# Transposing the normalised activations on TensorE, and running the q, k and v projections one after the other, in an eight-core attention and feed-forward layer

## The chip, the cores and the metric

The kernel runs on the 8 cores of one Trainium2 chip. Every core takes one of the eight sequences of the batch and the same weights; the cores exchange nothing. The metric is the device time in microseconds (us) of the slowest core. Times of single instructions come from one profiled execution, recorded on its slowest core.

## What is computed

For each sequence `x` (2048 tokens by 2048 features) the reference does, in float32:

```python
xn = (x - mean(x)) / sqrt(var(x) + 1e-5)
q, k, v = split(xn @ Wq), split(xn @ Wk), split(xn @ Wv)     # 16 heads of 128
q, k = rope(q), rope(k)                                      # two halves of a head, cos and sin
beta = clip(sigmoid(xn @ Wg + bg), 0.8, 0.9995)
phi_q, phi_k = elu(q) + 1, elu(k) + 1
# per head and token t: S = S*beta_t + phi_k_t (x) v_t ; z = z*beta_t + phi_k_t
#                       y_t = (phi_q_t . S) / (phi_q_t . z + 1e-6)
s = y @ Wo + bo
g = silu(W_down(silu(W_gate(xn)) * W_up(xn)))                # weights from int32 codes and scales
out = x + s * g
```

`rope` of a head is `[xe*c - xo*s, xe*s + xo*c]` for its halves `xe`, `xo` of 64.

## The kernel before

The program is a list of operations with buffers that they read and write. A helper class, `Prog`, puts each operation in the stream of its engine in the order of the Python code, and adds a semaphore wait for every hazard between declared buffers: a reader waits for the last writer, and a writer waits for the last writer and for all readers since. So an operation that declares a read it does not need makes the next writer of that buffer wait for it. Engines run their streams strictly in order. `P.barrier()` makes every engine wait for everything before it. DMAs are issued in the streams too: `sp` is SyncE's queue, `se` ScalarE's (ACT), `ge` GpSimd's (POOL).

There are four stretches.

**Layernorm stage (lines 404 to 455).** Ahead of it stand six preparation jobs that unpack feed-forward weights (DVE work in line 346), and the loads of the gate matrix `wgb` and of the first q and k weight blocks into `ws0` and `ws1` (32 DMAs on POOL's queue, line 386). Then a loop runs over 16 token tiles `m` of 128 tokens. A pass loads `x` (line 415, 1 MB, issued in ACT's stream), sums it on DVE (417), squares and sums it on ACT (419), makes mean and variance on DVE (422 to 433), takes the root on ACT (437), and writes the normalised bf16 tile `xnb` on DVE (439, 441). The load of pass `m+1` is issued in ACT's stream right behind the root of pass `m`. The tile is stored to the DRAM tensor `xn_sp` (446, POOL's queue). After every fourth pass 16 transposing DMAs on SyncE's queue (450) read 512 tokens back into `xnT`, the transposed activations in SBUF, a feature block `k` of 128 on the partitions and the tokens in the free dimension. A barrier follows (456).

**Projection stage (lines 458 to 675).** First the decay factors `beta` of the first half of the tokens (`emit_beta_half`, `_chunk`, `_tail`). Then for each of four column blocks `nb` of 512 columns (four heads): for each `m` a q block and a k block in turn (`qk_block`), and then 16 v blocks. The second half of the beta work stands ahead of the sixth q block of `nb = 0`. A q or k block is 16 accumulating matmuls of 128x512 on PE, and then, in this order of the streams:

- ACT copies the PSUM bank to `qf` (579), and writes the two halves of `qf` swapped into `swp` (584, 587);
- DVE multiplies `qf` by the cosines into `tmp` (590);
- POOL multiplies `swp` by the signed sines (595);
- DVE adds them (601) and takes the minimum with 0 into `mnb` (604), ACT takes the exponential (607), DVE adds the positive part (609) and scales by a decay vector into the bf16 buffer `ob` (619), which SyncE stores (627);
- in a k block POOL also makes the second, rescaled k (635), stored too (641).

q uses PSUM banks 0 to 2 and k banks 3 to 5; v uses `m % 6`. A v block is 16 matmuls (661), one ACT copy into `ob` (669), which has two buffers here, and a store (672). The v weights are loaded into the buffers `raws` (551), at the top of `nb`; the q and k weights of `nb+1` are issued behind the last k block. All weight loads are 16 DMAs of 128x512 on POOL's queue for each block, in POOL's stream. A barrier follows.

**Recurrence stage and output stage (lines 679 to 1099).** The chunked recurrence mixed with the gate and up matmuls, then the output projection and the down matmuls. The change does not touch them.

## Time and profile before

| | us |
|---|---|
| median of 2 runs | 4965.28 |
| the 2 runs | 4919.13 and 5011.43 |
| the profiled execution, its own time | 4914.65 |
| its span, slowest core (core 6) | 4913.1 |
| spans of the eight cores | 4810.3 to 4913.1 |
| layernorm stage and what stands ahead, to the first matmul of the projection stage | 397.9 |
| projection stage, to the barrier | 398 to 1462 |

| engine | busy us in the span | share |
|---|---|---|
| PE (TensorE matmul) | 3227.4 | 66% |
| DVE (VectorE) | 1041.4 | 21% |
| ACT (ScalarE) | 612.5 | 12% |
| POOL (GpSimd) | 694.9 | 14% |

The timeline of a trace lists instructions in the order of their starts: start in us from the span's start, duration, engine, line, operation, `output<-inputs` with shapes, and in brackets how long the engine stood idle before it and what released it. `x16` means 16 instructions in one row. An engine name with a `q` behind it is its queue issuing a DMA. The view of windows gives the busy time of each engine in a stretch, with the number of instructions and the clock granted to TensorE (1.00 is 2.4 GHz). The view of groups (by form) gives for each line and operation the busy time and the mean duration in ns.

### The profile page before, as it was taken

The numbers are of one execution on the slowest core, as the hardware profiler recorded it, in microseconds if no ns is written. First come the engines' busy times: TensorE is split into PE (matmuls) and PEld (weight loads), VectorE is DVE, ScalarE is ACT, GpSimd is POOL, SyncE is SP. The second block draws the span as 40 slices with busy tenths as digits, with TensorE's granted clock in tenths as the row PEclk, the third lists the DMA queues.
The fourth block names the chain that finished last, engine by engine and source line by source line (L and its number), as shares of the span: only waits on it lengthen the run. The fifth ranks groups of instructions, "written<-read, shape, count | busy, mean of one in ns | idle before, by whom it ended". The sixth has DMA issues, their size and how long they took to land.

```text
span 4913.1 us, 44147 instructions; the slowest of 8 cores (4810.3 to 4913.1 us)
## 1 busy us (share of the span) xinstructions
PE 3227.4 (66%) x15056; PEld 1487.5 (30%) x15056; DVE 1041.4 (21%) x1702; ACT 612.5 (12%) x1149; POOL 694.9 (14%) x721
## 2 busy tenths in 40 slices
PE   0004568677761778885879878886525888538888
PEld 0002223233320333332334434443412333213333
DVE  1233535353630111111111111111300000000000
ACT  0111123232320111110111111110100000000000
POOL 0101244434420000000000000000010000100000
PEclk9998789898985889987889989897557899868898
DMA  7872041414129544436354354245384444664343
GB/s 151 178 172 48 21 79 43 83 38 88 36 52 184 117 108 97 109 86 135 81 106 101 78 129 100 73 100 112 103 140 106 129 124 123 133 127 115 114 128 94
DMA packets 698811, 508.55 MB, mean 104 GB/s; under 512 B 428000, under 2 KB 630752, under 8 KB 692448
## 3 DMA queue, kind: packets, MB, share of 16 engines
q0 software_dynamic: 69360, 181.49, 17.7%
q1 hardware_dynamic: 459760, 162.73, 15.4%
q10 hardware_dynamic: 169472, 161.52, 12.6%
q8 instruction: 124, 2.03, 0.2%
q14 instruction: 95, 0.78, 0.1%
HBM read 337.83 MB, written 176.16 MB: 105 GB/s over the span
## 4 chain that ended last, share of the span: by engine, by line
PE 43%; DMA 19%; DVE 9%; SPq 9%; issue 7%; POOL 7%; ACT 5%; ACTq 1%; DVEq 0%; POOLq 0%
PE pb L739 11%; PE pb L747 10%; PE pb L1065 10%; SPq L1011 6%; PE pb L990 5%; POOL swp L595 4%; DMA raws<-wqg 4%; DMA raws<-wqu 4%; DMA v_sp<-ob 3%; DMA yTm<-yt_sp 2%; PE pb L863 2%; DVE tmp L601 2%; DMA xb<-x 2%; DMA raws<-wqd 1%; SPq L785 1%
## 5 line engine op out<-in xcount | busy, mean ns | idle before, releaser
L739 PE MATMUL pb<-xnT,wgT 128*128 128x512 bf16 x2816 | 719.8, 414 | 99.0 <-DVE Am L812 69.6
L747 PE MATMUL pb<-xnT,wuT 128*128 128x512 bf16 x2816 | 657.7, 388 | 109.7 <-DVE gub L760 87.3
L1065 PE MATMUL pb<-wdT,guTm 128*128 128x512 bf16 x2464 | 534.1, 379 | 0.0
L570 PE MATMUL pb<-ws,xnT 128*128 128x512 bf16 x1920 | 453.9, 397 | 111.4 <-ACT qf L579 109.9
L739 PEld LDWEIGHTS pb<-xnT,wgT 128*128 128x128 bf16 x2816 | 285.0, 105 | 463.3 <-issue 217.1
L747 PEld LDWEIGHTS pb<-xnT,wuT 128*128 128x128 bf16 x2816 | 279.8, 100 | 460.5 <-issue 142.9
L990 PE MATMUL pb<-wos,yTm 128*128 128x512 bf16 x960 | 276.2, 459 | 171.4 <-DMA yTm<-yt_sp 171.4
L1065 PEld LDWEIGHTS pb<-wdT,guTm 128*128 128x128 bf16 x2464 | 241.0, 98 | 290.8
L570 PEld LDWEIGHTS pb<-ws,xnT 128*128 128x128 bf16 x1920 | 190.6, 101 | 373.6 <-issue 178.4
L470 PE MATMUL pb<-xnT,wgb 128*16 128x512 bf16 x64 | 17.9, 442 | 423.6 <-DMA xnT<-xn_sp 397.9
L661 PE MATMUL pb<-raws,xnT 128*128 128x512 bf16 x1024 | 227.5, 386 | 95.9 <-ACT qf L579 95.9
L756 POOL TENSOR_TENSOR gub<-upsb,gsb 128x512 bf16<-128x512 bf16 x88 | 101.3, 1152 | 1245.4 <-ACT upsb L753 1245.3
L595 POOL TENSOR_TENSOR swp<-swp,ssgn 128x512 f32<-128x512 f32 x128 | 213.0, 1664 | 356.1 <-ACT swp L587 356.1
L1078 POOL TENSOR_TENSOR gtl<-gtl,xtl 128x512 f32<-128x512 f32 x64 | 80.8, 1263 | 1175.2 <-DVE gtl L1075 785.0
L744 ACT ACTIVATE gsb<-pb 128x512 bf16<-128x512 f32 x176 | 105.1, 597 | 1039.3 <-PE pb L739 777.8
L990 PEld LDWEIGHTS pb<-wos,yTm 128*128 128x128 bf16 x960 | 107.0, 114 | 340.6 <-issue 271.3
L1075 DVE TENSOR_TENSOR gtl<-gtl,stl 128x512 f32<-128x512 f32 x64 | 45.2, 707 | 755.0 <-ACT gtl L1072 520.2
L1072 ACT ACTIVATE gtl<-pb 128x512 f32<-128x512 f32 x64 | 38.2, 597 | 1280.1 <-PE pb L1065 355.3
L760 DVE SCALAR_TENSOR_TENSOR gub<-pb,gsb 128x512 bf16<-128x512 f32 x88 | 60.8, 691 | 618.8 <-PE pb L846 236.0
L1055 PE MATMUL pb<-wdT,guTm 128*128 128x512 bf16 x352 | 95.2, 437 | 140.6 <-DMA wdT<-wd_sp 140.0
L590 DVE TENSOR_TENSOR tmp<-qf,cosb 128x512 f32<-128x512 f32 x128 | 139.8, 1092 | 167.3 <-ACT qf L579 167.3
L661 PEld LDWEIGHTS pb<-raws,xnT 128*128 128x128 bf16 x1024 | 101.2, 99 | 222.2 <-issue 106.1
(110 smaller groups left out, 2338.0 us busy)
## 6 DMA issues: line engine op xcount, KB each, us to landing
guTm<-gu_sp ACTq DMA_DIRECT2D x64, 704.0 KB, 9.1
raws<-wqg POOLq DMA_DIRECT2D x11, 2048.0 KB, 19.4
wg_sp<-raws POOLq DMA_DIRECT2D x11, 2048.0 KB, 7.7
raws<-wqu POOLq DMA_DIRECT2D x11, 2048.0 KB, 16.6
wu_sp<-raws POOLq DMA_DIRECT2D x11, 2048.0 KB, 7.8
gu_sp<-gub ACTq DMA_DIRECT2D x176, 128.0 KB, 2.2
raws<-wqd POOLq DMA_DIRECT2D x16, 1408.0 KB, 12.3
wd_sp<-raws POOLq DMA_DIRECT2D x16, 1408.0 KB, 5.7
```

The source lines that it names most:

```text
L570: P.mm_group([(lambda e, k=k, m=m, sl=sl, pbank=pbank: e.matmul(pb[pbank][:, 0:512], xnT[:, k * L + m * 128:k * L + (m + 1) * 128], wslot[ ...
L590: P.op("ve", lambda e, pq4=pq4, m=m, t1_=t1_: e.tensor_tensor(t1_[:].rearrange("p (h x j) -> p h x j", h=4, x=2), pq4, cosb[:, m * 64:(m + ...
L595: P.op("ge", lambda e, m=m, swp_=swp_: e.tensor_tensor(swp_[:].rearrange("p (h j) -> p h j", h=4), swp_[:].rearrange("p (h j) -> p h j", h=4),
L601: P.op("ve", lambda e, t1_=t1_, swp_=swp_: e.tensor_tensor(t1_[:], t1_[:], swp_[:], ALU.add), reads=[tmp1B[pp], swpB[pp]], writes=[tmp1B[pp]])
L661: P.mm_group([(lambda e, k=k, m=m, vs=vs, pbank=pbank: e.matmul(pb[pbank][:, 0:512], xnT[:, k * L + m * 128:k * L + (m + 1) * 128], raws[v ...
L739: P.mm_group([(lambda e, k=k, t=t, tb=tb, sl=sl: e.matmul(pb[6][:, 0:512], wgT[sl][:, k * FS + t * 128:k * FS + (t + 1) * 128], xnT[:, k * ...
L744: P.op("se", lambda e, ii=ii: e.activation(gsb[ii][:], pb[6][:, 0:512], AF.Silu), reads=[pbB[6]], writes=[gsbB[ii]])
L747: P.mm_group([(lambda e, k=k, t=t, tb=tb, sl=sl: e.matmul(pb[7][:, 0:512], wuT[sl][:, k * FS + t * 128:k * FS + (t + 1) * 128], xnT[:, k * ...
L756: P.op("ge", lambda e, ii=ii: e.tensor_tensor(gub[ii][:], upsb[ii][:], gsb[ii][:], ALU.mult), reads=[upsbB[ii], gsbB[ii]], writes=[gubB[ii]])
L990: P.mm_group([(lambda e, k=k, msl=msl, sl=sl, pbank=pbank: e.matmul(pb[pbank][:, 0:512], yTm[msl][:, k * 128:(k + 1) * 128], woslot[sl][:, ...
L1011: (lambda e, kh=kh, n2=n2, j=j: e.dma_start(wdT[j][:, kh * DDS:(kh + 1) * DDS], wd_sp[n2 * DDS:(n2 + 1) * DDS, kh * 128:(kh + 1) * 128], t ...
L1065: e.matmul(pb[pbank][:, 0:DDS], guTm[msl][:, kh * 256 + mi * 128:kh * 256 + (mi + 1) * 128], wdT[j][:, kh * DDS:(kh + 1) * DDS], start=(kh ...
```

## The change

It does three things.

1. **Layernorm stage.** The store to `xn_sp` and the 64 transposing DMAs are gone. In their place each pass has, in two halves of 8 feature blocks: 8 transposes on PE of a 128x128 bf16 block into one PSUM bank `pbt` ([128, 1024] bf16), and one DVE copy of 1024 columns from `pbt` to `xnT`. `pbt` has one buffer, so the second half's transposes wait for the first half's copy. `pbt` takes the eighth PSUM bank during this stage. A bf16 identity `identb` is made once.
2. **Order and weight loads.** The projections run as 12 phases of 16 blocks: q, k, v of `nb = 0`, then of `nb = 1`, and so on. All use `ws0` and `ws1` in turn. At the top of each phase the 16 loads of the next phase's weights are issued; they wait for the matmuls of the phase before, which read the same slot. The load of the first k block moves from ahead of the layernorm stage to behind its barrier. `raws` no longer holds v weights. All phases use six PSUM banks in turn (`m % 6`), and `swp`, `tmp` and `mnb` four buffers in turn.
3. **No `qf`.** ACT's two swapping copies and DVE's cosine multiply read the PSUM bank directly. The copy of line 579 is gone. The cosine multiply now also declares a read of `swp`, which it does not use.

```diff
-        load_wslot_group(wk_h, 0, 1)
...
-                P.dma("ge", lambda e, m=m, xn=xn: e.dma_start(xn_sp[m * 128:(m + 1) * 128, :], xn[:]),
-                      reads=[xnB], writes=[xn_spB[m]], sem=f"dxn{hh}{sl}")
-                if (m + 1) * 128 == (hh + 1) * LH:
-                    P.dma_group("sp", [
-                        (lambda e, k=k, hh=hh: e.dma_start(
-                            xnT[:, k * L + hh * LH:k * L + (hh + 1) * LH],
-                            xn_sp[hh * LH:(hh + 1) * LH, k * 128:(k + 1) * 128], transpose=True))
-                        for k in range(KT)],
...
+                GK = min(8, KT)
+                for half8 in range((KT + GK - 1) // GK):
+                    k0_ = half8 * GK
+                    P.mm_group([(lambda e, k2=k2, xn=xn, k0_=k0_: e.transpose(
+                        pbt[:, (k2 - k0_) * 128:(k2 - k0_) * 128 + 128],
+                        xn[:, k2 * 128:(k2 + 1) * 128], identb[:]))
+                        for k2 in range(k0_, min(KT, k0_ + GK))],
+                        reads=[xnB, identB], writes=[pbtB])
+                    P.op("ve", lambda e, m=m, k0_=k0_, GK=GK: e.tensor_copy(
+                        xnT[:].rearrange("p (k t) -> p k t", t=L)
+                        [:, k0_:min(KT, k0_ + GK), m * 128:(m + 1) * 128],
+                        pbt[:, 0:(min(KT, k0_ + GK) - k0_) * 128]
+                        .rearrange("p (k t) -> p k t", t=128)),
+                        reads=[pbtB], writes=[xnTB[hh]])
...
-                pbank = (m % 3) if pname == "q" else 3 + (m % 3)
...
-                P.op("se", lambda e, pbank=pbank, qf_=qf_: e.activation(
-                    qf_[:], pb[pbank][:, 0:512], AF.Copy),
-                    reads=[pbB[pbank]], writes=[qfB[qp]])
-                pq4 = qf_[:].rearrange("p (h x j) -> p h x j", h=4, x=2)
...
-            for nb in range(NB):
-                load_v_group(nb, nb % 2)
-                for m in range(MT):
...
-                    qk_block(nb, "q", m, 0)
-                    qk_block(nb, "k", m, 1)
-                if nb + 1 < NB:
-                    load_wslot_group(wq_h, nb + 1, 0)
-                    load_wslot_group(wk_h, nb + 1, 1)
...
+            projseq = [(nb, pname, w_h) for nb in range(NB)
+                       for pname, w_h in (("q", wq_h), ("k", wk_h), ("v", wv_h))]
+            pi = 0
+            for nb, pname, w_h in projseq:
+                    sl = pi % 2
+                    pi += 1
+                    if pi < len(projseq):
+                        nnb, _, nw_h = projseq[pi]
+                        load_wslot_group(nw_h, nnb, pi % 2)
+                    for m in range(MT):
+                        if pi == 1 and NBH > 1 and m == 5:
...
+                        pbank = m % 6
...
+                        pp = m % 4
+                        swp_, t1_, mn_ = swp[pp], tmp1[pp], mnb_[pp]
+                        pq4 = pb[pbank][:, 0:512].rearrange("p (h x j) -> p h x j", h=4, x=2)
+                        s4 = swp_[:].rearrange("p (h x j) -> p h x j", h=4, x=2)
+                        P.op("se", lambda e, pq4=pq4, s4=s4: e.activation(s4[:, :, 0, :],
+                                                                         pq4[:, :, 1, :], AF.Copy),
+                             reads=[pbB[pbank]], writes=[swpB[pp]])
...
+                        P.op("ve", lambda e, pq4=pq4, m=m, t1_=t1_: e.tensor_tensor(
+                            t1_[:].rearrange("p (h x j) -> p h x j", h=4, x=2), pq4,
+                            cosb[:, m * 64:(m + 1) * 64][:, None, None, :]
+                            .broadcast_to([128, 4, 2, 64]), ALU.mult),
+                            reads=[pbB[pbank], swpB[pp], constsB], writes=[tmp1B[pp]])
+                        P.op("ge", lambda e, m=m, swp_=swp_: e.tensor_tensor(
+                            swp_[:].rearrange("p (h j) -> p h j", h=4),
...
+                            reads=[swpB[pp], ssgnB], writes=[swpB[pp]])
```

The rest of a block (lines 601 to 643) is as before.

## Rows read from the trace of the kernel before

**Rows 1.** Windows: stretch, us, busy PE, PEld, DVE, ACT, POOL, clock, DMA share, GB/s.

```profile
738.00:923.00 185.00, 125.81 (x519) 51.73 (x518) 108.41 (x151) 61.06 (x125) 75.06 (x51) 0.88 0.14 40
```

**Rows 2.** Timeline, one layernorm pass: start us, duration us, engine, line, operation.

```profile
242.56 2.29 DVE L417 TENSOR_REDUCE stat<-xb 128x1 f32<-128x2048 f32 x1 [5.01 <-DMA xb<-x]
...
248.27 0.33 ACTq L415 DMA_DIRECT2D xb<-x  x1
...
248.77 1.35 DVE L441 TENSOR_SCALAR xnb<-xb,stat 128x2048 bf16<-128x2048 f32 x1
```

**Rows 3.** Timeline, the fourth and sixteenth pass and the end of the layernorm stage.

```profile
217.95 2.29 DVE L417 TENSOR_REDUCE stat<-xb 128x1 f32<-128x2048 f32 x1 [6.19 <-DMA xb<-x]
...
363.16 2.29 DVE L417 TENSOR_REDUCE stat<-xb 128x1 f32<-128x2048 f32 x1 [3.23 <-DMA xb<-x]
...
397.94 5.26 PE L470 MATMUL pb<-xnT,wgb 128*16 128x512 bf16 x16 [397.94 <-DMA xnT<-xn_sp]
```

**Rows 4.** Timeline, first and last of eight 128-column matmuls on PE.

```profile
3401.12 0.27 PE L828 MATMUL pb<-qTg,st_b 128*128 128x128 bf16 x1 [3.64 <-ACT st_b L905]
...
3401.82 0.31 PE L833 MATMUL pb<-Am,vch 128*128 128x128 bf16 x1
```

**Rows 5.** Page, costliest groups: a DVE operation that reads 512 PSUM columns.

```profile
L760 DVE SCALAR_TENSOR_TENSOR gub<-pb,gsb 128x512 bf16<-128x512 f32 x88 | 60.8, 691 | 618.8 <-PE pb L846 236.0
```

**Rows 6.** Timeline, from the exponential of a q block to that of the k block.

```profile
820.01 0.63 ACT L607 ACTIVATE mnb<-mnb 128x512 f32<-128x512 f32 x1 [4.09 <-DVE mnb L604]
820.55 0.58 ACT L579 ACTIVATE qf<-pb 128x512 f32<-128x512 f32 x1
820.74 0.69 DVE L609 SCALAR_TENSOR_TENSOR tmp<-tmp,mnb 128x512 f32<-128x512 f32 x1 [0.82 <-ACT mnb L607]
...
821.61 0.69 DVE L619 TENSOR_TENSOR ob<-tmp,a_tm 128x512 bf16<-128x512 f32 x1 [0.17 <-DVE tmp L609]
...
822.22 0.68 DVE L590 TENSOR_TENSOR tmp<-qf,cosb 128x512 f32<-128x512 f32 x1
822.34 1.69 POOL L595 TENSOR_TENSOR swp<-swp,ssgn 128x512 f32<-128x512 f32 x1 [3.75 <-ACT swp L587]
...
824.13 0.69 DVE L601 TENSOR_TENSOR tmp<-tmp,swp 128x512 f32<-128x512 f32 x1 [1.23 <-POOL swp L595]
...
825.45 0.63 ACT L607 ACTIVATE mnb<-mnb 128x512 f32<-128x512 f32 x1 [3.25 <-DVE mnb L604]
```

**Rows 7.** Timeline, onward to the exponential of the next q block.

```profile
826.18 0.69 DVE L609 SCALAR_TENSOR_TENSOR tmp<-tmp,mnb 128x512 f32<-128x512 f32 x1 [0.82 <-ACT mnb L607]
...
827.08 1.56 POOL L635 TENSOR_TENSOR ob<-tmp,r_tm 128x512 bf16<-128x512 f32 x1 [3.06 <-DVE tmp L609]
...
827.65 1.53 DVE L590 TENSOR_TENSOR tmp<-qf,cosb 128x512 f32<-128x512 f32 x1
...
828.60 1.71 POOL L595 TENSOR_TENSOR swp<-swp,ssgn 128x512 f32<-128x512 f32 x1
...
831.73 0.63 ACT L607 ACTIVATE mnb<-mnb 128x512 f32<-128x512 f32 x1 [4.09 <-DVE mnb L604]
```

**Rows 8.** Timeline of POOL and of DVE in the recurrence stage, one moment.

```profile
3192.48 1.16 POOL L756 TENSOR_TENSOR gub<-upsb,gsb 128x512 bf16<-128x512 bf16 x1 [18.53 <-ACT upsb L753]
...
3192.64 0.16 DVE L901 TENSOR_TENSOR st_f<-st_f,pb 128x4 f32<-128x4 f32 x1 [0.17 <-DVE st_f L898]
```

**Rows 9.** Timeline, last k block of a column block, to the next q block.

```profile
681.04 57.16 PE L661 MATMUL pb<-raws,xnT 128*128 128x512 bf16 x256 [25.24 <-ACT qf L579]
...
688.39 1.69 POOL L595 TENSOR_TENSOR swp<-swp,ssgn 128x512 f32<-128x512 f32 x1 [3.75 <-ACT swp L587]
...
694.63 8.54 POOL L386 DMA_DIRECT2D ws<-wq  x16
...
746.28 1.26 POOL L595 TENSOR_TENSOR swp<-swp,ssgn 128x512 f32<-128x512 f32 x1 [5.63 <-ACT swp L587]
```

**Rows 10.** Timeline, a group of 16 matmuls of 512 columns after a pause.

```profile
1815.43 6.47 PE L747 MATMUL pb<-xnT,wuT 128*128 128x512 bf16 x16 [12.13 <-DVE gub L760]
```

More of the change, by code:

```diff
@@ L276, in build_program @@
         P.op("ve", lambda e: e.tensor_scalar(out=identf[:], in0=iraw[:], scalar1=0.0, scalar2=None,
+                                             op0=ALU.is_equal), reads=[identB], writes=[identB])
+        P.op("ve", lambda e: e.tensor_scalar(out=identb[:], in0=iraw[:], scalar1=0.0, scalar2=None,
                                              op0=ALU.is_equal), reads=[identB], writes=[identB])
@@ L404, in build_program @@
         with contextlib.ExitStack() as s1:
+            pbt = s1.enter_context(nc.psum_tensor("pbt", [128, 1024], BF16))
+            pbtB = P.buf("pbt")
             xbuf = [sb(f"xb{i}", [128, DM], F32, stack=s1) for i in range(3)]
@@ L445, in build_program @@
                 hh = (m * 128) // LH
-                P.dma("ge", lambda e, m=m, xn=xn: e.dma_start(xn_sp[m * 128:(m + 1) * 128, :], xn[:]),
-                      reads=[xnB], writes=[xn_spB[m]], sem=f"dxn{hh}{sl}")
-                if (m + 1) * 128 == (hh + 1) * LH:
-                    P.dma_group("sp", [
-                        (lambda e, k=k, hh=hh: e.dma_start(
-                            xnT[:, k * L + hh * LH:k * L + (hh + 1) * LH],
-                            xn_sp[hh * LH:(hh + 1) * LH, k * 128:(k + 1) * 128], transpose=True))
-                        for k in range(KT)],
-                        reads=[xn_spB[mm2] for mm2 in range(hh * LH // 128, (hh + 1) * LH // 128)],
-                        writes=[xnTB[hh]], sem=f"dxnt{hh}")
+                GK = min(8, KT)
[12 more added lines that the diff above has]
+                        reads=[pbtB], writes=[xnTB[hh]])
+        pb.append(st.enter_context(nc.psum_tensor("pb7", [128, 512], F32)))
         P.barrier()
@@ L537, in build_program @@
             emit_beta_tail(0)
-            qf = [sb(f"qf{i}", [128, 512], F32, stack=s2) for i in range(2)]
-            qfB = P.bufs("qf", 2)
             swp = [sb(f"swp{i}", [128, 512], F32, stack=s2) for i in range(4)]
@@ L547, in build_program @@
             outbB = P.bufs("ob", 4)
-            def load_v_group(nb, vs):
-                for j in range(2):
-                    P.dma_group("ge", [
-                        (lambda e, k=k, nb=nb, vs=vs: e.dma_start(
-                            raws[vs][:, k * 512:(k + 1) * 512],
-                            wv_h[k * 128:(k + 1) * 128, nb * 512:(nb + 1) * 512]))
-                        for k in range(j * KT // 2, (j + 1) * KT // 2)],
-                        writes=[rawsB[vs]], sem=f"dv{vs}h{j}")
@@ L645, in build_program @@
-            for nb in range(NB):
-                load_v_group(nb, nb % 2)
-                for m in range(MT):
-                    if nb == 0 and NBH > 1 and m == 5:
-                        emit_beta_half(1)
-                        for c1 in range(NC // NBH, NC):
-                            emit_beta_chunk(c1)
-                        emit_beta_tail(1)
-                    qk_block(nb, "q", m, 0)
-                    qk_block(nb, "k", m, 1)
-                if nb + 1 < NB:
-                    load_wslot_group(wq_h, nb + 1, 0)
-                    load_wslot_group(wk_h, nb + 1, 1)
-                vs = nb % 2
-                for m in range(MT):
-                    pbank = m % 6
-                    P.mm_group([(lambda e, k=k, m=m, vs=vs, pbank=pbank: e.matmul(
-                        pb[pbank][:, 0:512], xnT[:, k * L + m * 128:k * L + (m + 1) * 128],
-                        raws[vs][:, k * 512:(k + 1) * 512],
-                        start=(k == 0), stop=(k == KT - 1))) for k in range(KT)],
-                        reads=[xnT_half_tok(m * 128), rawsB[vs]], writes=[pbB[pbank]])
-                    osl = m % 2
-                    ob = outb[osl]
-                    obB = outbB[osl]
-                    P.op("se", lambda e, pbank=pbank, ob=ob: e.activation(
-                        ob[:], pb[pbank][:, 0:512], AF.Copy),
-                        reads=[pbB[pbank]], writes=[obB])
-                    P.dma("sp", lambda e, m=m, nb=nb, ob=ob: e.dma_start(
-                        v_sp[m * 128:(m + 1) * 128, nb * 512:(nb + 1) * 512], ob[:]),
-                        reads=[obB], writes=[v_spB[m][nb]], sem=f"dvs{m % 2}")
```

163 lines of the change are left out of this document (80 added, 83 removed).

## Prediction

> **What bounds the kernel now.** I read the table of spans first (all eight cores within 2.1%, so one core can stand for all), then the chain of waits, then the timeline wherever the change touches it. Everything it touches ends before 1462 us. The layernorm stage ends at 397.94, when the last transposing DMA lets the first matmul go [rows 3]. Its loop is a serial chain: a pass issues the load of x for the next only after its own root, DVE's sum waits for that load, and 5.71 us later (248.27 less 242.56) the next load is issued [rows 2]. From the fourth to the sixteenth sum it takes 145.2 us, 12.1 for each of 12 passes, of which 12.1 - 5.7 = 6.4 is the wait for x [rows 3].
>
> In the q and k blocks no engine is full: in 185 us PE is busy for 126, DVE 108, ACT 61, POOL 75 [rows 1]. What sets the pace is a ring of single instructions. ACT runs in order, so a block's two swaps stand behind the exponential of the block before; POOL waits for them, DVE's add for POOL, and the next exponential for DVE. From exponential to exponential it takes 5.44 us after a q block (825.45 less 820.01) [rows 6] and 6.28 after a k block (831.73 less 825.45), where POOL first has the second k of 1.56 us to make [rows 7]. The v blocks are the one place where PE is the bound: 57.16 us for 256 matmuls, 3.57 for a block [rows 9].
>
> **The change, part by part. 1, transposes.** Count from the issue of the next x load. DVE starts the normalised tile at 0.50 and ends it at 1.85 [rows 2]. Eight 128-column matmuls take from 3401.12 to 3401.82 + 0.31 = 3402.13, so 1.0 us [rows 4]; handing over costs about 0.1 to 0.2 each way (POOL's end to DVE's start at 824.13 is 0.10) [rows 6]. The copy of 1024 PSUM columns isn't in the trace. The nearest row reads 512 PSUM columns in 0.69 us [rows 5]. The lower bound for 1024 is 0.69 (if a 16-bit column costs half); the upper comes from a rate: a quarter of the row is fixed cost (0.16 us, that of the 4-column operation [rows 8]), and the rest, 0.53, doubles, so 1.22. I take 1.22, since no row shows DVE reading PSUM faster. The two halves are serial, because `pbt` has one buffer: 1.85 + 2 x (0.1 + 1.0 + 0.1 + 1.22) + 0.1 = about 6.8. DVE runs in order, so the next sum can't start before. x used to arrive at 6.4 on average; without the traffic of the removed stores and transposes it comes a little sooner, but DVE is now the later one. A pass becomes 5.71 + 6.9 = 12.6 us, and 12 of them 151 instead of 145.2: 6 us lost. The first three passes run beside half as many weight loads and no stores; I give them 3 us of gain, an estimate without a row. The end gains most. Before, 397.94 - 363.16 = 34.8 us pass from the last sum to the first matmul, for the store and the last 16 transposing DMAs [rows 3]. Now it is 5.71 + 6.8 + 0.1 = 12.6. The stage: +6 - 3 - 22 = **-19 us**.
>
> **2, the ring without `qf`.** Put the exponential's start at 0. ACT can start the first swap at 0.54, where `qf` started, and be done with both by about 1.4. That alone would have POOL's sine multiply start at 1.5 instead of 2.33 [rows 6]. But the cosine multiply now declares a read of `swp`, and POOL writes `swp`: POOL must wait for DVE. DVE still has the positive part (0.73) and the scaling (1.60) of the block before, and starts the cosine multiply at 2.21 (820.01 to 822.22), to end at 2.90 [rows 6]. DVE to POOL costs 0.21 (826.18 + 0.69 to 827.08) [rows 7], so POOL starts at 3.11. It gains one thing there: beside a DVE operation with two SBUF inputs it takes 1.69 [rows 6], and alone 1.26 [rows 9]. It ends at 4.37; DVE's add follows at 4.47 and the exponential 1.32 later (824.13 to 825.45): **5.79 us for a q block**, where the half-pair cost 5.44.
>
> In a k block POOL makes the second k from 1.63 to 3.19 and starts the sines at 3.15 [rows 7]. Before, the cosine multiply was stretched by that, to 1.53 us, and then stretched the sines to 1.71 [rows 7]. Now it has only one SBUF input. Whether it still queues behind POOL is the open price. One row says no: a DVE operation with one PSUM and one SBUF input started 0.16 us into a POOL multiply and took 0.16 us [rows 8]. Then POOL takes 1.26, ends at 4.41, and **a k block is 5.83 us** (6.28). If it queues, it ends at 3.73, POOL starts at 3.94, and the block is 6.62.
>
> A pair is 11.62 instead of 11.72: the copy that was removed stood on the ring, and the new wait takes its place. PE needs 3.6 us for a block at speed and 5.3 after a pause [rows 3, 9], and has six banks to run ahead.
>
> **3, order and loads.** From the first sines of a column block to the last k's, before: 16 x 5.44 + 15 x 6.28 = 181.2. After: 15 x 5.79 + 15 x 5.83 and the turn from q to k. At that turn POOL's stream has the 16 loads of v in front of the first k sines; they take 8.54 [rows 9], so the turn is 1.26 + 8.54 + 0.1 = 9.9, and the sum 184.2: +3 for each of 4. Before, all loads were issued under v blocks, where POOL had nothing else. From the last k sines to the next q sines it was 57.9 (688.39 to 746.28) [rows 9]. After, the fourth v block finds its bank when the last cosine multiply is done, about where those sines start; 13 blocks of 3.57 are 46.4, then POOL issues the next k's loads, 8.54, and the q sines come at 55.2: -2.7, and about as much for the other two turns of this kind and for the last v phase (46.4 + 3 to the barrier for about 53). That is 4 x -3 = -12. The loads themselves lie hidden: 16 fewer are in flight under v than before, and those were done in time. The beta work at the sixth q block is entered with PE further ahead, for which I take one group of matmuls, -4. The stage: +12 - 12 - 4 = **-4 us**.
>
> The Trainium skill has a rule that speaks against this turn (SBUF — State Buffer, Who interferes with whom): DMAs issued by GpSimd wait for the shared port while DVE runs a two-port mode, which an SBUF-only minimum can be. It would hold a load for at most one such operation; the sum would rise by a few us, and no row here shows it.
>
> **The sum.** -19 - 4 = -23 us on the profiled execution's 4914.65, so 4892; I round to **4890**. That execution lies 4 us below the faster of the two timed runs and 1% below their median 4965; the runs differ by 92 us among themselves, which is more than the change.
>
> **Rivals.**
>
> *A, the stage comes out faster (4877).* If the PSUM copy costs 0.69, a pass ends at 5.75 and the load of x is the later again: 12 passes gain about 1 us each and the tail 1, so 15 off. For it: the data are 16 bits wide. Against it: no row. The Trainium skill (VectorE: DVE Perf Modes, The perf-mode tier table) allows a copy from PSUM up to twice the rate, which would give just this; no run here shows it yet.
>
> *B, transposes do not overlap (4931).* If each of the 8 takes its full 0.31 us [rows 4], a half of a pass takes 2.5 instead of 1.0 and a pass 15.6: 3 us x 12 passes and 3 at the end, +39. The stage then loses 20 us instead of gaining them, so this too is slower than before. For it: PE stands idle before each group. Against it: eight matmuls of that size did overlap [rows 4]. The Trainium skill (TensorE: Matmul & The Clock Gate, Part 4) has about 275 ns for a transpose inside a kernel, which would come to nearly this.
>
> *C, the cosine multiply still queues behind POOL (4939, slower than before).* +0.79 for 15 k blocks of 4 phases: +47. It decides by itself as soon as it costs over 0.4 us in a k block. Against it, the one row above [rows 8]; for it, that this row is of 4 columns.
>
> *D, PE's clock (5019, slower by 2.1%).* A q or k phase leaves PE idle for a third of the time. A group that runs mostly at the lower level, 1.2 GHz, after a pause takes 6.47 [rows 10]. If blocks did that throughout, PE would be the ring: (6.8 - 5.81) x 128 = +127. It decides once a group is over 5.8. Against it: the share of PE's work is the same as before, where the granted clock was 0.88 [rows 1].
>
> *E, an unforeseen gain or loss outside these stages*, through other timing of DMAs between cores.
>
> **How the numbers follow.** Forecast 0.50, A 0.18, B 0.12, C 0.10, D 0.04, E 0.06. The low end is A with 35 us of luck in the arrival of x and in v's stores: 4840. The high end takes in B and C, and the 92 us between two executions of one kernel on top of the forecast: 4985. D is left out. A measurement of this kernel can tell about 2%, which is 98 us. Only D and part of E are beyond it on the slow side, and part of E on the fast side: faster 0.04, within 2% 0.90, slower 0.06.
>
> **What would show it.** The first matmul of line 470 or its successor at about 379 us instead of 397.9; passes of 12.6 us; a DVE copy of 1.2 us. Exponentials 5.8 us apart in q and in k; POOL's sines at 1.26 us everywhere, and idle until the cosine multiply ends; the cosine multiply at 0.69 everywhere. A hole of some 9 us in POOL's sines at the turn to k. The projection stage about as long as before (1064 us). If exponentials are 5.0 us apart, the declared read does not cost what I say; if they are 6.6 in k, it is C.

## The result, and the profile after

| | before | after |
|---|---|---|
| median of many runs, us | 4972.75 (42 runs) | 4898.49 (43 runs) |
| the profiled execution, its own time | 4914.65 | 4899.47 |
| its span, slowest core | 4913.1 | 4897.7 |
| first matmul of the projection stage, slowest core | 397.9 | 369.1 |
| projection stage, slowest core, length to its barrier | 1064 | 1061 |

In part of the executions of either kernel (11 of the 44 on record of after) one die or both ran at a lower clock and took longer; the ratios below leave them out and the medians above don't, so the 74 us between these medians are not the size of the change. The ratio of after to before is **0.9937, interval 0.9916 to 0.9957**: 0.63% faster, 31 us of some 4930, and "the same" by a bound of 2%. Timed again in a later series it was 0.9934 [0.9909, 0.9959].

The busy times of the profiled execution of after (page, part 1; engine, us, share of the span):

```profile
PE 3286.3 (67%) x15312; PEld 1519.9 (31%) x15312; DVE 1009.3 (21%) x1735; ACT 528.1 (11%) x1021; POOL 632.1 (13%) x705
```

ACT is 84 us less busy, POOL 63, DVE 32, and the kernel only 31 us faster. Busy time that goes away isn't time gained: part of it lay on no path that sets the end, and part, as the experiments show, was replaced by waits. PE has 256 matmuls more, the transposes.

**A layernorm pass of after** (timeline, from one sum over x to the next), which answers to [rows 2, 3]:

```profile
226.87 2.28 DVE L421 TENSOR_REDUCE stat<-xb 128x1 f32<-128x2048 f32 x1
...
232.57 0.33 ACTq L419 DMA_DIRECT2D xb<-x  x1
...
233.07 1.34 DVE L445 TENSOR_SCALAR xnb<-xb,stat 128x2048 bf16<-128x2048 f32 x1
...
234.67 1.01 PE L453 MATMUL pbt<-identb,xnb 128*128 128x128 bf16 x8 [8.58 <-DVE xnb L445]
235.79 0.69 DVE L458 COPY xnT<-pbt 128x1024 bf16<-128x1024 bf16 x1 [1.37 <-PE pbt L453]
...
236.76 1.01 PE L453 MATMUL pbt<-identb,xnb 128*128 128x128 bf16 x8 [1.08 <-DVE xnT L458]
237.95 0.69 DVE L458 COPY xnT<-pbt 128x1024 bf16<-128x1024 bf16 x1 [1.47 <-PE pbt L453]
238.56 2.27 DVE L421 TENSOR_REDUCE stat<-xb 128x1 f32<-128x2048 f32 x1
```

The sum at 238.56 has no bracket: it waits for nothing, x is long there, and DVE itself is the limit. A pass is 11.7 us (238.56 less 226.87). Eight transposes take 1.01 us, as the row of eight matmuls had it [rows 4]; the copy of 1024 columns takes 0.69, the lower bound.

The end of that stage (timeline):

```profile
366.65 0.69 DVE L458 COPY xnT<-pbt 128x1024 bf16<-128x1024 bf16 x1 [1.52 <-PE pbt L453]
368.67 8.48 POOL L389 DMA_DIRECT2D ws<-wk  x16 [186.87 <-issue]
...
369.11 6.10 PE L479 MATMUL pb<-xnT,wgb 128*16 128x512 bf16 x16 [2.64 <-issue]
```

**A q block of after** (timeline, from one exponential to the next), which answers to [rows 6]:

```profile
803.23 0.63 ACT L626 ACTIVATE mnb<-mnb 128x512 f32<-128x512 f32 x1 [4.34 <-DVE mnb L623]
803.77 0.37 ACT L603 ACTIVATE swp<-pb 128x256 f32<-128x256 f32 x1
...
804.23 0.39 ACT L606 ACTIVATE swp<-pb 128x256 f32<-128x256 f32 x1
804.83 0.69 DVE L635 TENSOR_TENSOR ob<-tmp,a_tm 128x512 bf16<-128x512 f32 x1 [0.17 <-DVE tmp L628]
805.44 0.68 DVE L609 TENSOR_TENSOR tmp<-pb,cosb 128x512 f32<-128x512 f32 x1
...
806.27 1.26 POOL L614 TENSOR_TENSOR swp<-swp,ssgn 128x512 f32<-128x512 f32 x1 [4.46 <-DVE tmp L609]
...
807.64 0.69 DVE L620 TENSOR_TENSOR tmp<-tmp,swp 128x512 f32<-128x512 f32 x1 [1.51 <-POOL swp L614]
...
808.96 0.63 ACT L626 ACTIVATE mnb<-mnb 128x512 f32<-128x512 f32 x1 [4.34 <-DVE mnb L623]
```

From 803.23 to 808.96 it is 5.73 us. The swaps are done at 804.62, and the sines start at 806.27, released by DVE's cosine multiply (L609), as the bracket says: the declared read of `swp` is what POOL waits for.

This block is the last of its q phase, and the turn to the k phase follows it (timeline of POOL):

```profile
806.27 1.26 POOL L614 TENSOR_TENSOR swp<-swp,ssgn 128x512 f32<-128x512 f32 x1 [4.46 <-DVE tmp L609]
807.48 8.55 POOL L389 DMA_DIRECT2D ws<-wv  x16
815.92 1.40 POOL L614 TENSOR_TENSOR swp<-swp,ssgn 128x512 f32<-128x512 f32 x1
```

From sines to sines it is 9.65 us, and the last ones wait for nothing but the 16 loads in front of them.

**The turn from a v phase to the next q phase** (timeline of POOL), which answers to [rows 9]:

```profile
665.41 1.27 POOL L614 TENSOR_TENSOR swp<-swp,ssgn 128x512 f32<-128x512 f32 x1
...
671.23 8.56 POOL L389 DMA_DIRECT2D ws<-wq  x16
710.99 0.54 POOL L389 DMA_DIRECT2D ws<-wk  x1 [31.20 <-PE pb L582]
711.71 7.95 POOL L389 DMA_DIRECT2D ws<-wk  x15 [0.18 <-issue]
719.56 1.40 POOL L614 TENSOR_TENSOR swp<-swp,ssgn 128x512 f32<-128x512 f32 x1
```

It is 719.56 - 665.41 = 54.2 us from the last k sines to the first q sines (the other two: 56.2 and 54.0), and at the end the 16 loads of the next k weights stand in POOL's stream in front of the sines.

**The groups of after in the projection stage** (by form: busy us, mean ns of one | idle before, releaser):

```profile
L582 PE MATMUL pb<-ws,xnT 128*128 128x512 bf16 x2880 | 666.4, 392 | 113.4 <-DVE tmp L609 112.7 <-PE pb L582 0.3
...
L614 POOL TENSOR_TENSOR swp<-swp,ssgn 128x512 f32<-128x512 f32 x128 | 162.7, 1271 | 374.5 <-DVE tmp L609 374.5
...
L609 DVE TENSOR_TENSOR tmp<-pb,cosb 128x512 f32<-128x512 f32 x128 | 87.5, 684 | 146.2 <-ACT swp L606 146.2
```

All of POOL's idle time before the sines is laid to L609, and L609 itself has a mean of 684 ns over 128 blocks, q and k alike.

**By stages.** The slowest core is not the same one in every profile. The starts of the stages, averaged over all eight cores of a profile, scatter less (us):

| profile | layernorm stage | projection stage | from there to the end | end |
|---|---|---|---|---|
| before | 392.2 | 1062.7 | 3415 | 4870 |
| before, second profile | 396.3 | 1070.9 | 3449 | 4917 |
| after | 363.9 | 1061.1 | 3443 | 4868 |
| after, second profile | 367.6 | 1063.2 | 3446 | 4877 |
| after, third profile | 367.4 | 1066.5 | 3445 | 4879 |

The layernorm stage gives 394.3 - 366.3 = 28 us and the projection stage 1066.8 - 1063.6 = 3. The first pair of profiles alone seems to say that 28 us are taken back in the later stages (3415 against 3443), which the change doesn't touch. The second profile of the kernel before shows 3449 there, and the experiments e1 to e8 below, whose later stages are the same code, lie between 3405 and 3447: a difference of 28 is within the scatter between executions. The ratio agrees: its 31 us are the 28 and the 3 of the two stages, so within its interval no cost in the later ones is left to explain.

### The profile page after: what moved, and what is told of

The parts are those of the page before. It is cut to its first block, busy times and chain, and to the rows that moved or that the text cites. A ratio compares the mean times of both kernels' runs of the same rounds, so it can differ in the third digit from the quotient of the medians.

```text
span 4897.7 us, 44788 instructions; the slowest of 8 cores (4844.4 to 4897.7 us)
## 1 busy us (share of the span) xinstructions
PE 3286.3 (67%) x15312; PEld 1519.9 (31%) x15312; DVE 1009.3 (21%) x1735; ACT 528.1 (11%) x1021; POOL 632.1 (13%) x705
## 4 chain that ended last, share of the span: by engine, by line
PE 49%; DMA 13%; DVE 11%; SPq 8%; POOL 7%; issue 6%; ACT 3%; ACTq 1%; DVEq 1%; POOLq 0%
PE pb L724 12%; PE pb L732 11%; PE pb L1050 10%; SPq L996 5%; PE pb L975 5%; PE pb L582 4%; DMA raws<-wqg 3%; POOL swp L614 3%; DMA raws<-wqu 3%; DMA yTm<-yt_sp 2%; PE pb L848 2%; DVE tmp L628 2%; DVE tmp L620 2%; ACT mnb L626 2%; POOL ob L651 1%
## 5 line engine op out<-in xcount | busy, mean ns | idle before, releaser
L724 PE MATMUL pb<-xnT,wgT 128*128 128x512 bf16 x2816 | 733.4, 420 | 100.0 <-DVE Am L797 70.8
L582 PE MATMUL pb<-ws,xnT 128*128 128x512 bf16 x2880 | 666.4, 392 | 113.4 <-DVE tmp L609 112.7
L582 PEld LDWEIGHTS pb<-ws,xnT 128*128 128x128 bf16 x2880 | 284.7, 100 | 493.0 <-issue 189.1
L453 PE MATMUL pbt<-identb,xnb 128*128 128x128 bf16 x256 | 32.4, 306 | 334.1 <-DVE xnb L445 316.9
L614 POOL TENSOR_TENSOR swp<-swp,ssgn 128x512 f32<-128x512 f32 x128 | 162.7, 1271 | 374.5 <-DVE tmp L609 374.5
L848 PE MATMUL pb<-rrow,sel 4*128 4x128 f32 x512 | 108.1, 374 | 62.8 <-ACT rrow L845 62.8
L626 ACT ACTIVATE mnb<-mnb 128x512 f32<-128x512 f32 x128 | 80.7, 631 | 590.2 <-DVE mnb L623 590.2
L791 PE MATMUL pb<-qTg,kTg 128*128 128x128 bf16 x256 | 28.4, 244 | 169.7 <-DMA kTg<-kt_sp 169.7
## 6 DMA issues: line engine op xcount, KB each, us to landing
raws<-wqu POOLq DMA_DIRECT2D x11, 2048.0 KB, 16.5
```

What stands on the lines that cost most here:

```text
L582: P.mm_group([(lambda e, k=k, m=m, sl=sl, pbank=pbank: e.matmul(pb[pbank][:, 0:512], xnT[:, k * L + m * 128:k * L + (m + 1) * 128], wslot[ ...
L614: P.op("ge", lambda e, m=m, swp_=swp_: e.tensor_tensor(swp_[:].rearrange("p (h j) -> p h j", h=4), swp_[:].rearrange("p (h j) -> p h j", h=4),
L626: P.op("se", lambda e, mn_=mn_: e.activation(mn_[:], mn_[:], AF.Exp), reads=[mnB[pp]], writes=[mnB[pp]])
L724: P.mm_group([(lambda e, k=k, t=t, tb=tb, sl=sl: e.matmul(pb[6][:, 0:512], wgT[sl][:, k * FS + t * 128:k * FS + (t + 1) * 128], xnT[:, k * ...
L848: P.mm_group([(lambda e, hl=hl, rrow_=rrow_: e.matmul(pb[4][:, hl * 128:(hl + 1) * 128], sel4[0:HG, hl * 128:(hl + 1) * 128], rrow_[:], st ...
```

## The experiments

Theory 1 was my sum with the copy corrected: the layernorm stage gives nearly all, the rings of q and k cancel. Rival theories: the rings give more and the loads take it back; the copy-free ring alone would have done it; the end gain is lost later to contention.

**Each part alone.** `e1_ln_only` is the kernel before with part 1 only:

```diff
-                P.dma("ge", ... xn_sp[m * 128:(m + 1) * 128, :], xn[:]) ...
-                    P.dma_group("sp", [ ... transpose=True ...
+                    P.mm_group([ ... e.transpose(pbt[...], xn[...], identb[:]) ...
+                    P.op("ve", ... e.tensor_copy(xnT[...], pbt[...]) ...
```

> The kernel before with the first part of the change alone: transposes on PE in the layernorm stage, projections as before, the first k weights still loaded ahead of that stage. Theory (the whole gain lies in the layernorm stage, and the later stages keep it): the first matmul of the projection stage at about 371 us instead of 397.9, the projection stage 1064 us as before, the time 26 to 28 us below the kernel before (ratio 0.9945). Rival 1 (the gain is given back in the recurrence stage, as the one profile of the changed kernel suggests, where 15 of 30 us are gone by its end): ratio 0.997 or nearer to 1. Rival 2 (part of the gain comes from the k load's move): first matmul 5 to 8 us later than 369.

Measured: ratio 1.0005 [0.997, 1.004], a miss in the total, which by its number is on the side of rival 1. The layernorm stage came out at 372.2 (mean of cores), the projection stage at 1072.0. Since the stage had done what was expected and the total had not, I timed it again beside the kernel after.

> Once more the kernel before with the transposes on PE alone; its first measurement gave a ratio of 1.0005 (0.997 to 1.004) where 0.9945 was expected, with a projection stage of 1072 us. Theory (chance: the scatter of the v phases and later stages): ratio 0.993 to 0.997 this time, first matmul at 371 us, projection stage 1063 to 1071 as in the two profiles of the kernel before. Rival (given back: with the interleaved projections the earlier end of the layernorm stage is lost again): ratio 0.999 or above again, projection stage 1072 or longer.

Measured: 0.9967 [0.9938, 0.9995], as the theory had it this time; stages 370.1 and 1069.4. By the mean span of the eight cores (over the executions that the ratios use) the first gave 10 us and the second 16.5, with 95% intervals of some 7 and 12 us either way, where the stage alone gives 23 (394.3 - 371.2). Part of that goes in the projection stage (1070.7 for 1066.8), which is within what its own repeats differ by (1062.7 and 1070.9 in the two profiles of before). The rest is not explained, and stays open.

`e2_proj_only` is the kernel after with the layernorm stage of before (the diff above, turned round).

> The changed kernel with the layernorm stage of before (store and transposing DMAs), projections and loads as changed. Theory: the projection stage takes 1061 us instead of 1064 (pairs 11.57 us instead of 11.72, the turn to k costs 4 us each, the v phases give 3 us each), the layernorm stage gains at most 5 us from the k load that no longer stands ahead of it, so the time is 2 to 8 us below before (ratio 0.9985 to 0.9995). Rival (the projections carry the gain): ratio 0.995 or below.

Measured: ratio 0.998 [0.9932, 1.0029], projection stage 1061.0, layernorm stage 388.8; mean span 18 us shorter. The two parts alone come to 28 to 34 us of mean span (10 or 16.5, and 18, each with an interval of 7 to 12 us either way), and the kernel after has 33.8 where it was timed again: that fits a plain sum, but intervals as wide as this could hide ten microseconds of interplay. The layernorm stage tells one more thing. With the transposes and the k load ahead (e1) it is 371; in after, where the 16 loads of the first k block stand behind the barrier, 364 to 368; without the transposes but with that move (e2), 389 for 394. The move itself is worth some 5 us. My sum had it only in the 3 us that I gave, without a row, to the first three passes.

**What the declared read costs.** `e3_no_pool_wait` gives the order between ACT's swaps and DVE's multiply a buffer of its own, so that POOL no longer waits for DVE:

```diff
-                             reads=[pbB[pbank]], writes=[swpB[pp]])
+                             reads=[pbB[pbank]], writes=[swpB[pp], ordB[pp]])
...
-                            reads=[pbB[pbank], swpB[pp], constsB], writes=[tmp1B[pp]])
+                            reads=[pbB[pbank], ordB[pp], constsB], writes=[tmp1B[pp]])
```

The order itself can't go. The multiply uses no data of `swp`, but the declared read also keeps DVE off the PSUM bank until ACT has read it. The Trainium skill (PSUM — Partial Sum Buffer, PSUM bank collisions raise a hardware error) asks for just that, reads against reads too. No run here tried it otherwise.

> The changed kernel, but DVE's cosine multiply is ordered behind ACT's swaps by a marker of its own instead of by a read of swp, so that POOL's sine multiply no longer waits for it. Theory (that wait is what keeps a q block at 5.73 us): POOL's sines start at about 1.5 us after the exponential instead of 3.1, but then collide with DVE's scaling, which has two SBUF inputs and starts at 1.6: it waits until POOL is done (2.6), the cosine multiply ends at 3.9, and a q block is 5.3 to 5.4 us; k blocks stay at 5.84, since POOL makes the second k first. 60 q steps x 0.35 = 20 us below the changed kernel, ratio to before 0.989. Rival 1 (no collision): a q block is 4.3 to 4.8 us, 60 us below the changed kernel. Rival 2 (the wait does not set the pace): q blocks stay at 5.73.

Measured: ratio 0.9908 [0.9881, 0.9935] on a chip where the kernel before stood beside it; projection stage 1037.6, 24 us shorter than after's 1061.1. A q block takes 5.42, a k block still 5.83 (timeline of this kernel, one q block):

```profile
754.49 0.63 ACT L627 ACTIVATE mnb<-mnb 128x512 f32<-128x512 f32 x1 [4.04 <-DVE mnb L624]
...
755.48 0.38 ACT L607 ACTIVATE swp<-pb 128x256 f32<-128x256 f32 x1
756.01 1.26 POOL L615 TENSOR_TENSOR swp<-swp,ssgn 128x512 f32<-128x512 f32 x1 [4.16 <-ACT swp L607]
756.09 1.73 DVE L636 TENSOR_TENSOR ob<-tmp,a_tm 128x512 bf16<-128x512 f32 x1 [0.17 <-DVE tmp L629]
757.75 0.68 DVE L610 TENSOR_TENSOR tmp<-pb,cosb 128x512 f32<-128x512 f32 x1
758.60 0.69 DVE L621 TENSOR_TENSOR tmp<-tmp,swp 128x512 f32<-128x512 f32 x1 [0.17 <-DVE tmp L610]
```

POOL now starts at 756.01, behind the second swap, 1.52 after the exponential instead of 3.04. Yet the add comes only 0.3 earlier (4.11 for 4.41). POOL gets in 0.08 us ahead of DVE's scaling L636, which has two inputs in SBUF, and that one takes 1.73 instead of 0.69: it ends 0.55 behind POOL (757.82 and 757.27), and the cosine multiply and the add stand behind it on DVE. One wait goes and most of its time comes back as another. Over 64 q blocks, 64 x 0.31 = 20 us, near the 24 of the stage. The gain over after is shown by the stage (1036 to 1039 on all cores, against 1059 to 1066) and not by the total, where the two intervals meet.

**What the copy to `qf` was worth.** `e5_qf_back` puts the copy back into the kernel after, all else the same:

```diff
+                        P.op("se", ... e.activation(qf_[:], pb[pbank][:, 0:512], AF.Copy),
+                            reads=[pbB[pbank]], writes=[qB_])
-                        pq4 = pb[pbank][:, 0:512].rearrange("p (h x j) -> p h x j", h=4, x=2)
+                        pq4 = qf_[:].rearrange("p (h x j) -> p h x j", h=4, x=2)
```

> The changed kernel with the copy of the PSUM bank to qf put back (two buffers): the swaps and the cosine multiply read SBUF again. Theory (the removed copy is worth nothing in q blocks, where POOL waits for the cosine multiply anyway; in k blocks the multiply from PSUM escapes POOL's second k, which one with two SBUF inputs does not): q blocks stay at 5.7 to 5.9 us, k blocks grow from 5.84 to 6.6, the cosine multiply takes up to 1.5 us in k blocks and POOL's sines stay at 1.26; 60 x 0.8 = 48 us above the changed kernel, ratio to before about 1.003. Rival (the copy itself was on the ring): both kinds of block grow by 0.6.

Measured: ratio to before 0.9998 [0.9966, 1.0029], projection stage 1100.2, 39 more than after; q blocks 5.81, k blocks 6.56 (timelines of POOL and of DVE, one k block):

```profile
848.74 1.50 POOL L657 TENSOR_TENSOR ob<-tmp,r_tm 128x512 bf16<-128x512 f32 x1 [3.11 <-DVE tmp L634]
850.93 1.26 POOL L620 TENSOR_TENSOR swp<-swp,ssgn 128x512 f32<-128x512 f32 x1 [0.69 <-DVE tmp L615]
```

```profile
848.65 0.69 DVE L641 TENSOR_TENSOR ob<-tmp,ainv_tm 128x512 bf16<-128x512 f32 x1 [0.17 <-DVE tmp L634]
849.34 1.45 DVE L615 TENSOR_TENSOR tmp<-qf,cosb 128x512 f32<-128x512 f32 x1
```

With `qf` as its input the multiply takes 1.45 beside POOL's second k, and POOL then waits for it (0.69); read from PSUM, it takes 0.68 in the same place. This is rival C's mechanism made real: 0.72 for each of 60 k blocks is 43 us, 39 measured (37 against the mean of after's three profiles). The q blocks are 0.08 longer each and the turns behind v some 2.6 shorter, which makes up the difference. So dropping the copy is worth 37 to 39 us in the new order. It does not show against the kernel before, because the POOL wait and the loads took as much.

**What the loads in one piece cost.** `e4_spread_loads` puts one load into each of the 16 blocks of a phase, behind the sines; `e8_two_loads_a_block` puts two into each of the first 8:

```diff
-                        load_wslot_group(nw_h, nnb, pi % 2)          # 16 loads at the top of a phase
...
+                            if pi < len(projseq):                    # e4
+                                load_wslot_one(nw_h, nnb, pi % 2, m)
...
+                            if pi < len(projseq) and m < 8:          # e8
+                                load_wslot_one(nw_h, nnb, pi % 2, 2 * m)
+                                load_wslot_one(nw_h, nnb, pi % 2, 2 * m + 1)
```

> The changed kernel, with the 16 weight loads of the next phase issued one by one, each behind a block's sine multiply (or v copy), instead of all at the top of a phase. Theory (the block of 16 loads in POOL's stream is what makes the turn from q to k 9.65 us and delays the first q block behind v by 3 us): the turn becomes 5.8 to 6, the first sines of a q phase come at about 51 us behind the last k sines instead of 54 to 56; 4 x 3.8 + 3 x 3 = 24 us below the changed kernel, ratio to before about 0.988. Rival (POOL has no room for them in k blocks, where sines follow the second k at once): k blocks grow by up to 0.5 us, 30 us, and nothing is gained.

Measured: ratio 1.0044 [1.0027, 1.0061], slower than before (by less than 2%), a miss for theory and rival alike; projection stage 1115.4. The blocks keep their 5.73 and 5.83, but the last load is issued in the last block, while PE has run ahead into the next phase (waits of PE: us in total, times, longest):

```profile
PE pb L579 <- DMA ws<-wv: 78.3, 4, 21.2
...
PE pb L579 <- DMA ws<-wk: 72.6, 4, 18.4
```

> The changed kernel with the next phase's 16 loads issued two by two behind the sine multiplies (or v copies) of the first 8 blocks of a phase. One by one over 16 blocks they landed too late: PE stood 21 us in front of them at the start of v. Theory: the two issues (1.1 us) fit into POOL's idle 4.5 us of a q block and 3.1 us of a k block, the weights land with half a phase to spare, the turn from q to k takes 5.8 to 6.0 us instead of 9.65, the first sines of a q phase come 51 us behind the last k sines instead of 54 to 56: 4 x 3.8 + 3 x 3 = 24 us below the changed kernel, ratio to before 0.989. Rival (v is slower, because the loads that wait for v's predecessor's slot and the v copies' stores compete): nothing gained.

Measured: ratio 0.9846 [0.9813, 0.988], against 0.9934 [0.9909, 0.9959] for the kernel after on the same chip; projection stage 1033.3 against 1066.5. The turn from q to k (timeline of POOL):

```profile
801.57 1.27 POOL L624 TENSOR_TENSOR swp<-swp,ssgn 128x512 f32<-128x512 f32 x1 [4.46 <-DVE tmp L619]
807.30 1.26 POOL L624 TENSOR_TENSOR swp<-swp,ssgn 128x512 f32<-128x512 f32 x1 [4.46 <-DVE tmp L619]
808.50 1.13 POOL L397 DMA_DIRECT2D ws<-wv  x2
811.61 1.55 POOL L665 TENSOR_TENSOR ob<-tmp,r_tm 128x512 bf16<-128x512 f32 x1 [1.99 <-DVE tmp L642]
```

The turn is an ordinary block (5.73 for 9.65 in after): two loads of 1.13 together lie in POOL's idle time. v phases take 50.7, 52.4 and 50.7 for 54.2, 56.2 and 54.0. That is 4 x 3.9 + 10.6 = 26 us; the stage shows 33 against the profile of the same chip and 28 against the first profile of after.

**How far the layernorm stage goes.** `e6_fast_ln` issues the loads of x on SyncE's queue, uses two PSUM banks for the transposes, and puts the copies of tile m-1 behind the sum of tile m:

```diff
-                P.dma("se", lambda e, m=m, xb=xb: e.dma_start(xb[:], x_h[...]),
+                P.dma("sp", lambda e, m=m, xb=xb: e.dma_start(xb[:], x_h[...]),
...
+                if m > 0:
+                    emit_copies(m - 1)
...
-                        reads=[xnB, identB], writes=[pbtB])
+                        reads=[xnB, identB], writes=[pbtBs[half8]])
```

> The changed kernel with another order in the layernorm stage: x loads on SyncE's queue, so that they are issued as soon as a buffer is free; two PSUM banks for the transposes; DVE copies tile m-1 to xnT behind the sum of tile m, while ACT squares. Theory (a pass of 11.65 us is one serial chain from sum to copy): a pass becomes 7.5 us, the stage ends at about 300 us instead of 369, ratio to before about 0.98. Rival (the loads of x then set the pace): passes of 9 to 10 us, 30 us gained.

Measured: 4822.08 us in the profiled execution; the other four took 4943 to 5104, so there is no interval and the total stays unproven; layernorm stage 302.8, and that is on all eight cores (297.6 to 308.1). The timeline of a pass:

```profile
212.18 2.28 DVE L434 TENSOR_REDUCE stat<-xb 128x1 f32<-128x2048 f32 x1
212.52 1.86 PE L467 MATMUL pbt<-identb,xnb 128*128 128x128 bf16 x16 [6.28 <-DVE xnb L460]
214.38 1.48 DVE L421 COPY xnT<-pbt 128x1024 bf16<-128x1024 bf16 x2
214.61 1.91 ACT L438 ACTIVATE xnb<-xb 128x2048 bf16<-128x2048 f32 x1 [4.06 <-DVE stat L434]
...
219.64 2.28 DVE L434 TENSOR_REDUCE stat<-xb 128x1 f32<-128x2048 f32 x1
```

A pass is 7.46 us. The transposes run under the next sum, and the two copies under ACT's square.

**Scatter.** Both kernels were profiled once more on one chip, without other changes.

> The kernel before once more, for a second profile of it. Theory (the lengths of the recurrence and output stages scatter by 10 to 20 us from one execution to the next, for either kernel): the time from the end of the projection stage to the end of a core lies within 15 us of the 3415 us (mean of the 8 cores) of the first profile. Rival (the change gives back 15 to 28 us there): before stays at 3415 within 5 us, and the changed kernel at 3443.

> The changed kernel once more, for a second profile of it. Theory: from the end of the projection stage to the end of a core nearer to 3415 us than the first profile's 3443 (mean of the 8 cores). Rival (given back): 3443 again within 5 us.

Measured: 4940.82 and 4922.0, 19 us apart; the stages stand in the table of the result. Both theories missed: before moved by 34 us where I allowed 15, and after stayed at 3446. That before moved up to where after stands is what speaks against a cost. Timed again on another chip:

> The changed kernel itself, timed on the same chip as the next kernel. Theory: the time 28 to 32 us below the kernel before (ratio 0.994), the layernorm stage 28 us shorter, the projection stage 0 to 5 us shorter, the rest as long as before within the scatter.

Measured: 0.9934 [0.9909, 0.9959].

**All together.** `e9_all` is e6, e3 and e8 in one kernel.

> All that was found, in one kernel: the reordered layernorm stage, DVE's cosine multiply ordered by a marker of its own, and two loads a block. Theory: 62 us (layernorm), 24 us (marker) and 24 us (loads) below the changed kernel, so about 4785 us where the kernel before takes 4917: ratio 0.972 to 0.975. Rival (the later stages, or contention among the cores, take part of it back): ratio 0.98 or above.

Measured: ratio to before **0.9747 [0.9688, 0.9805]**, from three of its 6 runs (median of all 6: 4868.62, 4789.71 at the lowest); layernorm stage 298.3, projection stage 1014.7 (1007 to 1011 on six cores, 1030 on two). The interval reaches beyond 0.98, so it is clear that this kernel is faster than both others, and not clear that it is so by 2%. From sines to sines its k phases begin with 7.0 (POOL makes the second k ahead of the sines there), the others are 5.43 and 5.83.

## Why the prediction was right or wrong

**The number on record.** The sum said -23 us, and the comparison says -31 (the interval reaches from 21 to 41). The 4890 lies 8 us from where after landed (4898.49). But as a change it was wrong: against the median shown, 4965, it says -75 us, 1.5%, and that is over twice what was measured. **The step that failed is the last one of the sum**, where -23 was set on the profiled execution's 4914.65 and rounded to 4890, with the remark that this execution lies 1% below the median, and nothing was carried over. The median of two runs 92 us apart was the worse measure: in the three series timed since, the runs of the kernel before that the ratios use have medians of 4918, 4944 and 4936. A forecast that keeps its two statements together would have been 4942 against 4965, or "0.5% faster" against any of them; what the runs showed in place of the 75 us is 31.

**The term that was mis-sized: the copy from PSUM.** I took 1.22 us, it costs 0.69. Rival A had the price right, its pass of about 11.6 too, and the limit wrong. The passes, step by step:

| | predicted | measured |
|---|---|---|
| copy of 1024 columns | 1.22 | 0.69 |
| eight transposes | 1.0 | 1.01 |
| DVE's end to PE's start | 0.1 | 0.26 to 0.28 |
| PE's end to DVE's start | 0.1 | 0.11 to 0.18 |
| issue of the next x to the next sum | 6.9 | 5.99 |
| a pass | 12.6 (A: about 1 less) | 11.7 |
| twelve passes against before | +6 | -5 |
| first three passes | -3 | -4.0 |
| last sum to first matmul | 12.6 | 13.6 |

(A's own terms, 12 passes of 1 us and 1 at the end, are 13, where it says 15.) For A the load of x would have been the later again; the trace shows x never waited for after the first pass, so the arrival came forward by 0.4 or more (6.4 to under 5.99) once stores, transposes and the k load were gone. The end of the stage has 1.8 us from the last copy's end (367.34) to the first matmul (369.11), for which I had 0.1. The sum over the stage on the slowest core: the first sum 1.2 later, -4.0, -4.9, -21.2, so -28.8, for -19 predicted. The Trainium skill's rule (VectorE: DVE Perf Modes, The perf-mode tier table: a copy from PSUM up to twice the rate) agrees with the 0.69. I had given it 0.18 since no row showed it; the fact that the data are 16 bits wide should have weighed more.

**Rival B did not happen.** Eight transposes of 128 columns are done in 1.01 us, so they overlap as other matmuls of that size did [rows 4]. The figure of the Trainium skill (TensorE: Matmul & The Clock Gate, Part 4, about 275 ns for a transpose in a kernel) is near the mean duration of one (0.31 here), but not what a row of them costs, and the measurement decides.

**The ring was right to 0.06 us.** q block: 5.79 predicted, 5.73 measured; k block 5.83 and 5.84; POOL's sines 1.26 or 1.27 in 121 of 128 blocks (1.40 in the other seven); the multiply 0.68 or 0.69 everywhere. The declared read sets POOL's start as said, but what it costs is less than the 0.8 us between the prediction's 5.8 and its 5.0 without it: e3 takes it away and gains 0.31 a block, since DVE is next. The copy and the wait did take each other's place: e5 and e3 show 39 and 24 us, hidden in a stage that moved by 3.

**Rival C did not happen**, and e5 shows what it would have been. The one row of 4 columns [rows 8] was enough, and the Trainium skill's rule (SBUF — State Buffer, Who interferes with whom: one SBUF input does not contend, two do, and whoever comes first holds the ports) agrees in all four cases: L609 0.68, L615 of e5 1.45, L636 of e3 1.73 with POOL first, and POOL's 1.69 with DVE first [rows 6].

**Rival D did not happen.** In a stretch that holds one q phase and one k phase and no v blocks, as [rows 1] holds only q and k blocks, the granted clock is 0.89 for 0.88 (windows: stretch, us, busy PE, PEld, DVE, ACT, POOL, clock, DMA share, GB/s):

```profile
719.00:904.00 185.00, 128.47 (x524) 52.35 (x523) 96.26 (x155) 39.88 (x93) 70.53 (x65) 0.89 0.22 51
```

The groups of 16 matmuls that stand alone there take 3.61, a few up to 5.30, and D needed more than 5.8.

**The loads were right, the beta work was not**: the turn from q to k 9.9 predicted, 9.65 measured; last k to next q 55.2 and 54.8 (mean of three; 55.8 and 55.9 in the second and the third profile). Set out over the whole stage, as the mean of all cores in the two profiles of before and the three of after:

| | predicted | measured |
|---|---|---|
| to the first sines | no term | +0.5 |
| four sets of 16 q and 16 k blocks (the beta work is in the first) | +12 | +11.8 |
| three turns behind v, and the last v phase | -12 | -15.5 |
| beta work at the sixth q block | -4 | not seen |
| the stage | -4 | -3 |

The beta work lies in the first set, and that one grew by 4.1 us, the others by 2.3 to 2.9: nothing of the 4 us came, and 1 to 2 were lost. So -3 for -4 is in part luck, two misses that cancel.

The prediction had one more rule of the Trainium skill (SBUF — State Buffer, Who interferes with whom), that a DMA of POOL's waits while DVE runs an operation in a two-port mode. It changed nothing that can be seen: 16 loads take 8.55 at the turn to k, where DVE is at work, and 8.54 was the row before [rows 9].

**Rival E**, a gain or loss elsewhere, is not seen: the two stages account for the whole ratio, and the later ones differ by no more than their scatter.

**What stays open**: why part 1 alone gave 10 and 16.5 us in two timings when its stage gives 23, and why the beta term failed.

## What to carry to other kernels

State a forecast as a change, and put it on the same measure that it will be compared with: a profiled execution is one draw, and a median of two is another. When work leaves a ring of single instructions, follow what is late next, engine by engine, with the neighbours' order in mind: here a removed copy was worth 37 to 39 us and was paid back by one declared read and by 16 loads in one piece. Loads issued in a compute engine's stream are best spread over its idle gaps in the first half of the phase that hides them: in one piece they hold up the turn, spread to the last block they come too late.

## What the runs showed of the hardware

- A DVE copy of 128x1024 bf16 out of PSUM takes 0.69 us, as long as an operation on 512 float32 columns of PSUM [rows 5].
- Of an operation on DVE with two SBUF inputs and one of POOL's of the same size, the one that started 0.08 to 0.12 us earlier kept its time and the other was longer by a little less than the rest of it (POOL 1.26 and DVE 1.73 in e3, or DVE 0.68 and POOL 1.69 in [rows 6]). POOL's second k, 0.09 us behind such an operation, takes 1.50 (e5). With one input in PSUM, DVE takes 0.68 to 0.69 beside POOL.
- A load issued in POOL's stream takes it 0.53 to 0.6 us, alone, in pairs (1.13) or in a row of 16 (8.55).
- Between executions of one kernel, the later stages of this eight-core program differ by 34 us in their mean over the cores (3415 and 3449, both the kernel before), more than this whole change.
